# Leaving out 28 TensorE products with no reader, ahead of two expert stages of a two-layer block

## What was changed

Two calls of `keep_warm` are removed, of 10 and of 18 products. The other five calls stay: 10, 9 and 4 products near the start, 12 ahead of layer 1's mixer, and 48 after layer 1's experts.

```diff
@@ -1875,7 +1875,6 @@
                 first_product(g, u, m)
                 second_product(g - 1, 1 - u, of, (2, 3))
 
-            keep_warm(10, ps[3][:, 0:P])
             turn_x(0, 0)
             first_product(0, 0)
             with pe.Fori(0, LASTG // 4) as i:
@@ -2254,7 +2253,6 @@
                                        w2s[:, e * F1 + j * C:e * F1 + (j + 1) * C], start=(j == 0), stop=(j == 3))
                 mm.then_inc(o_mm, 1)
 
-            keep_warm(18, ps[2][:, 0:P])
             pe.wait_ge(f1_b, 64)
             turn_slots(0)
             slots_first(0)
```

## What the kernel has to compute

```python
# layer 0, expert stage: one expert of 8 for each token, hidden size 256
idx = argmax(softmax(x @ w_red @ wg_n.T))
h = gelu(take(x @ W1[e] + b1, idx))
o = take(h @ W2[e] + b2, idx) * scores
x = x + gb * o
# layer 1, expert stage: top 2 of 8, hidden size 512, at most 256 tokens an expert
# for each half of 2 sequences
h = gelu(xf @ W1[e] + b1[e]); ye = h @ W2[e] + b2[e]
out = out + combine[:, e][:, None] * ye
x = x + gb * out
```

## The kernel as it stood

| | |
|---|---|
| median of 3 runs | 799.49 us (794.81 to 801.02) |
| profiled execution: own time / span | 799.57 us / 797.8 us |
| busy PE, DVE, POOL, ACT | 710.8, 628.3, 581.3, 476.3 us |
| mean granted TensorE clock | 0.943 |
| line 1708 (`keep_warm`) | 222 matmul instructions, 275 ns median |
| of those, ahead of layer 0's experts | 20 instructions, from 93.55 us, 4.61 us long |
| of those, ahead of layer 1's experts | 36 instructions, from 728.09 us, 5.67 us long |
| granted clock 92 to 106 us, 106 to 108, 108 to 112 | 0.50, 0.90, 1.00 |
| line 560 (fetches of layer 0) on POOL | 39, mean 1017 ns, from 92.20 to 142.1 us |

### Profiler output for the unedited kernel

The page is one execution under the profiler, slowest core; times in us unless marked ns, Lnnn a source line. Parts: engine busy times, 40 slices in busy tenths (PEclk is TensorE's granted clock), DMA queues, the critical chain, the costliest instruction groups (busy, mean ns, idle before and its releaser), DMA issues.

```text
span 797.8 us, 34226 instructions
## 1 busy us (share of the span) xinstructions
PE 710.8 (89%) x14919; PEld 652.1 (82%) x14920; DVE 628.3 (79%) x1033; ACT 476.3 (60%) x768; POOL 581.3 (73%) x433
## 2 busy tenths in 40 slices
PE   5678787778899999999999999999999999876997
PEld 5357587667798988899999989889988999776997
DVE  6594655479798989899998999999998999876205
ACT  5574243338766756776686778667657775642930
POOL 6631377267899898889898988888887889823750
PEclk9695689989999999999999999999999999986999
DMA  8501324310520000000000000000000000071127
GB/s 322 202 28 54 123 77 102 70 34 9 157 73 13 7 7 7 10 7 7 7 7 7 20 3 3 17 3 3 3 17 4 3 16 18 4 258 38 50 93 264
DMA packets 33583, 42.89 MB, mean 54 GB/s; under 512 B 4000, under 2 KB 25648, under 8 KB 32928
## 3 DMA queue, kind: packets, MB, share of 16 engines
q1 hardware_dynamic: 29856, 33.99, 12.6%
q0 software_dynamic: 3296, 6.76, 3.2%
q10 hardware_dynamic: 288, 0.01, 0.0%
HBM read 26.65 MB, written 14.09 MB: 51 GB/s over the span
## 4 chain that ended last, share of the span: by engine, by line
PE 65%; DVE 12%; issue 9%; DMA 6%; POOL 4%; ACT 3%; POOLq 0%; SPq 0%; DVEq 0%; ACTq 0%
PE psum L1918 17%; PE psum L1973 7%; PE psum L1951 6%; PE psum L2018 6%; PE psum L2009 4%; PE psum L1966 3%; DMA arena<-h_rows,route 3%; PE psum L1980 3%; PE psum L1988 3%; PE psum L1959 2%; PE psum L2276 2%; PE psum L1777 1%; POOL arena L560 1%; PE psum L2241 1%; DVE small L1443 1%
## 5 line engine op out<-in xcount | busy, mean ns | idle before, releaser
L1918 PE MATMUL psum<-hT,w_qkv 128*128 128x128 f32 x1408 | 173.9, 280 | 4.5 <-ACT hT L930 1.9
L1918 PEld LDWEIGHTS psum<-hT,w_qkv 128*128 128x128 f32 x1408 | 164.4, 194 | 8.2 <-ACT hT L930 2.1
L619 POOL TENSOR_TENSOR arena<-arena,small 128x1024 f32<-128x1024 f32 x56 | 106.1, 1915 | 39.5 <-DVE small L1462 39.4
L598 POOL TENSOR_TENSOR arena<-arena 128x1024 f32<-128x1024 f32 x56 | 106.7, 1906 | 7.9 <-ACT arena L973 7.6
L584 POOL TENSOR_TENSOR arena<-arena 128x1024 f32<-128x1024 f32 x56 | 106.7, 1905 | 0.1
L1455 DVE TENSOR_REDUCE small<-arena 128x16 f32<-128x1024 f32 x60 | 73.0, 1217 | 11.2 <-ACT arena L962 9.0
L623 POOL TENSOR_TENSOR arena<-arena 128x1024 f32<-128x1024 f32 x28 | 65.9, 2354 | 11.9 <-DVE arena L1482 11.7
L1443 DVE TENSOR_REDUCE small<-psum 128x16 f32<-128x1024 f32 x60 | 72.7, 1213 | 0.0
L1449 DVE TENSOR_TENSOR arena<-psum,small 128x1024 f32<-128x1024 f32 x60 | 70.4, 1213 | 0.1
L942 ACT ACTIVATE arena<-psum 128x1024 f32<-128x1024 f32 x28 | 28.7, 1025 | 68.3 <-PE psum L1918 68.3
L560 POOL DMA_INDIRECT arena<-h_rows,route x39 | 39.6, 1017 | 39.7 <-issue 37.5
(11 more groups left out here) (334 smaller groups left out, 1627.9 us busy)
## 6 DMA issues: line engine op xcount, KB each, us to landing
y_rows<-hT SPq DMA_DIRECT2D x8, 512.0 KB
arena<-in_L_W_rows SPq DMA_DIRECT2D x2, 2048.0 KB, 11.5
arena<-y_rows SPq DMA_DIRECT2D x8, 512.0 KB, 8.9
o_rows<-arena SPq DMA_DIRECT2D x9, 256.0 KB, 2.5
x_sb<-in_x_rows SPq DMA_DIRECT2D x4, 512.0 KB, 6.2
arena<-in_L_W_rows SPq DMA_DIRECT2D x2, 1024.0 KB, 9.9
arena<-in_W_in_rows SPq DMA_DIRECT2D x4, 512.0 KB, 14.8
arena<-in_W_out_rows SPq DMA_DIRECT2D x4, 512.0 KB, 9.6
```

Of the source, the lines that this page charges most:

```text
L598: pool.tensor_tensor(x3, x3, lr[:, tile_of(t) * 32 + k * H:tile_of(t) * 32 + k * H + H].unsqueeze(2).to_broadcast([P, H, D]), ALU.mult).th ...
L619: pool.tensor_tensor(z4, z4, r3.unsqueeze(3).to_broadcast([P, 8, 2, CH]), ALU.mult).then_inc(done, 1)
L1918: mm = pe.matmul(ps[bank][:, p * P:(p + 1) * P], w_qkv[:, j * HD + p * P:j * HD + (p + 1) * P], hT[:, at:at + P], start=True, stop=True)
```

## Timing with the edit

New time over old: 1.0065, so slower.

With both rows of products left out the kernel takes 805.42 us (median of 25 runs, 801.32 to 809.01), against 800.62 us (25 runs, 794.80 to 804.51) for the kernel before: ratio 1.0065, 95% interval 1.0048 to 1.0083, or 3.8 to 6.6 us slower. The profiled execution took 803.92 us, with a span of 802.2 us. Runs of one kernel are spread over 8 to 10 us, so a single pair of traces says where time can go, and the timed ratios say how much goes there. A ratio here is the recorded one over all runs of the two kernels; it differs from the quotient of their medians by up to 0.0014.

A forecast was written before the change was run, and what follows sets the result against it. The prediction took GpSimd's transfers, not TensorE, to set the pace of layer 0's experts and the end of layer 1's. Terms: 799.5 + 2.7 (layer 1) + 0.3 (layer 0) = 802.5 us, range 798.5 to 807.5.

The forecast's parts named there:

- main term: Layer 1's experts: late from half clock, less GpSimd's slack; net 3.3 us, or 1.3 with earlier rise; 2.7 us taken.
- the term forecast as next to nothing: Layer 0's experts: a later clock rise gives TensorE a backlog, but GpSimd's 39 fetches set the pace; 0.3 us slower.
- Removing the products frees nothing, as both rows ended 0.79 and 0.23 us before the first gathered rows landed.: Ahead of both expert stages: removing 4.61 and 5.67 us of products frees nothing on the path.
- Layer 0's row is worth 0.3 us, since GpSimd's fetches set the pace there.: Layer 0's experts: 39 fetches at 1.3 us set the pace up to 143 us; 0.3 us slower.
- Layer 1's experts start at half clock.: Layer 1's experts: without the products TensorE idles from 728 to 734 us and starts at half speed.
- They run 3 to 5 us late, as the clock rises 6 to 10 us after the first turn.: Layer 1's first turns and products take twice as long: about 5 us late if clock rises near 744, 3 near 740.
- GpSimd sets the end of the stage and its slack takes up 1.7 us.: End of layer 1's experts: GpSimd's 32 transfers at 1.3 us set it; 1.7 us slack leaves 3.3 of 5 us.
- A clear loss of 13 us by a clock that stays at half for four experts.: Layer 1's experts: 15 - 1.7 = 13 us, at 813 us; slower by over 1% had chance 0.14.

## Looking back

### Why the forecast time was right and its main term was not

The kernel became 0.65% slower (805.42 us against 800.62), inside the forecast range of 798.5 to 807.5 us around 802.5. That was partly luck: the term forecast as the main one came out smaller, and the term forecast as next to nothing carried most of the loss.

The main cause is where blocks of 256 TensorE instructions begin. In layer 1's mixer, a long run of short products, TensorE idles up to 1.4 us at such a border, and at many borders not at all. Leaving out the 10 products ahead of layer 0's experts removes 40 instructions and moves every later border onto other products, at this kernel's expense. It was shown from three sides. With the 10 products replaced by as many tiny ones (the work gone, the instructions kept) the kernel took 798.81 us, against 798.79 us before (ratio 1.0009, 0.9980 to 1.0038). With the work kept in 40 fewer instructions it took 802.85 us (1.0049, 1.0024 to 1.0075). With 216 instructions added by 64 tiny products, which puts the borders at the same code as 40 removed, it took 802.47 us against 799.23 us (1.0045, 1.0015 to 1.0074). The traces agree: the time across the mixer's 104 borders is 25.8 to 27.5 us in four kernels with the borders as before and 27.6 to 32.0 in four with them moved, a mean of 3.4 us more, and the rest of the mixer takes 504.3 to 505.2 us in all eight. With both rows as tiny products, borders as before, the ratio was 1.0021; so the moved borders make 1.0065 - 1.0021 = 0.44%, about 3.5 us (1.0 to 6.1 by the two intervals) of the 5.2 us that 0.65% are.

The steps of the forecast, one by one:

- *Removing the products frees nothing, as both rows ended 0.79 and 0.23 us before the first gathered rows landed.* Held. TensorE idles 8.55 and 5.79 us there now, until the same rows land.
- *Layer 0's row is worth 0.3 us, since GpSimd's fetches set the pace there.* This step failed, and it was the largest. It was right on the stage (63.3 us before, 63.4 us after), and wrong to end the account at the stage: with this row alone left out the kernel took 805.84 us against 799.97 (1.0063). Its cost arose in the mixer, up to 500 us later, from instructions that do the same work as before.
- *Layer 1's experts start at half clock.* Held: granted clock 0.50 at their first turn, the first product 3.78 us instead of 1.99.
- *They run 3 to 5 us late, as the clock rises 6 to 10 us after the first turn.* Mis-sized. The rise came 4.9 us after the first turn (738.04 to 742.9), so one turn and one product of TensorE ran at half speed: 2.0 us.
- *GpSimd sets the end of the stage and its slack takes up 1.7 us.* Held in the one execution it was read from, and failed in the seven others. In the traced execution of the kernel before, TensorE did wait 1.4 us between its final products for rows that GpSimd had scattered, and that pair of traces differs by only 0.4 us from the first fetch to the end. In the other seven traces TensorE's own queue ends last, with no wait over 0.3 us: the last expert's product, the 48 products with no reader behind the experts (10.7 us), the final products. From the first turn to the first final product the five kernels with the 18 products at work took 43.7 us and the three without 45.75; from the first turn to the end of the span it is 62.1 to 62.6 us in four of the five and 64.2 in the three. There all of the 2.0 us arrives. The slack, too, was overstated: between the end of VectorE's addition and the scatter that waits for it pass 0.9 us (773.69 to 774.55), and with them the slack was 0.8 us. GpSimd waited twice, 0.94 and 0.98 us.
- *A clear loss of 13 us by a clock that stays at half for four experts.* Did not happen: the second expert's first product took 2.00 us.

So 2.7 + 0.3 us was forecast and about 2 + 3.5 us is what the runs give. Measured were 3.8 to 6.6 us by the ratio, and 4.8 us between the medians. Replacing both rows by tiny products, which leaves only the half clock, measured 1.7 us, with an interval from -0.5 to 3.8; the 2.0 us rest on the traces.

What stays open: layer 1's row alone, left out, measured 3.8 us (1.8 to 6.0), more than the 2.0 us that its products save on TensorE, and the two rows' single losses add up to 1.11%, more than the 0.65% of both. Layer 1's row moves borders only from layer 1's experts on, where no trace shows a loss beyond the 2.0; the excess wasn't told apart from chance. Nor was a part of the change in the clock's earlier fall at the end of the mixer, a stretch of 36.4 us before and 40.6 after: all three traces without the 18 products have the long stretch, but so has one of the five with them. Why a border costs 0 at one place and 1.4 us at another was not tried.

The Trainium skill says in "Runtime: NRT & Kernel Launch", section "Instruction fetch mechanics", that an engine's instructions are brought in blocks of 16 KiB, 256 instructions. The trace agrees: the gaps stand 256 instructions apart, and the instruction queue's packets are 16.4 kB. The same section has the cost of crossing such a border as "mostly hidden". Here it is not: 1.02 us at one border in three kernels, and about 3.4 us between one placement and another in the mixer's sum.

### What to carry to other kernels

Where TensorE runs through long code of short products, as in this mixer, a change of its instruction count moves stalls to other places behind it; here that alone cost 0.45 to 0.49%. Judge such a change with a twin that keeps the instruction count (the same number of tiny products), or its effect and the placement's are mixed. And follow a late engine's own queue to the end before granting it slack, in more than one execution: here the 48 products kept only for the clock made TensorE's queue the last to end in seven of eight.

### What the runs showed of the hardware

- TensorE's gaps of 0.4 to 1.4 us in the mixer stand at multiples of 256 instructions from each other, counted in order of execution, and this holds from kernel to kernel too. One of them is 1.02 us in three kernels with the same placement and 0.75 in the fourth.
- Without the 18 products ahead of layer 1's experts the granted clock rose from 0.50 to 1.00 at 4.9 to 5.3 us after the first turn; with them it had risen 1.7 to 3.1 us ahead of it. It is worth 2.0 us on TensorE, 43.7 against 45.75 us from the first turn to the first final product.
- The granted clock fell at different places in executions of nearly the same code: between the mixer's last work and layer 1's first fetch it fell first at 689.9 to 693.0 us in five of eight traces, at 698.4 in one, and at 709.0 and 710.6 in two. That stretch took 36.4 to 37.9 us in four of them and 40.6 to 40.9 us in the other four. What decides between them is not shown, so a pair of traces can show a loss of 4 us that the timed runs don't bear out.
